# Causal linear attention: scores, value products and state cut to squares of 64 tokens

**Profile.** How to read it: one execution, slowest core, us unless ns; L and a number is a source line. 1 busy time by engine, 2 the same in 40 slices (tenths; PEclk the granted TensorE clock), 3 DMA queues, 4 the chain that set the end, 5 groups by cost and what they waited for, 6 DMA issues and landing times.

```text
span 337.4 us, 15259 instructions; the slowest of 8 cores (333.4 to 337.4 us)
## 1 busy us (share of the span) xinstructions
PE 319.4 (95%) x6409; PEld 269.1 (80%) x6409; DVE 244.4 (72%) x565; ACT 215.7 (64%) x463; POOL 155.0 (46%) x233
## 2 busy tenths in 40 slices
PE   8978999999999999999999999999999997899993
PEld 7866888788888888888888888888878775668873
DVE  4577678678778778878678878778759557666865
ACT  2535867767876876876776876776864693535340
POOL 3511547525636624735533744543737253035432
PEclk9999999999999999999999999999999999999998
DMA  7202200110200020100120100021700000000000
GB/s 121 103 2 96 67 3 4 33 53 16 67 4 2 33 66 5 65 4 2 35 65 4 65 4 16 22 65 17 208 6 4 0 3 2 4 2 2 1 3 31
DMA packets 4631, 11.00 MB, mean 33 GB/s; under 512 B 652, under 2 KB 2004, under 8 KB 4564
## 3 DMA queue, kind: packets, MB, share of 16 engines
q1 hardware_dynamic: 4032, 9.66, 9.4%
q10 hardware_dynamic: 532, 0.37, 0.9%
HBM read 9.76 MB, written 0.26 MB: 30 GB/s over the span
## 4 chain that ended last, share of the span: by engine, by line
PE 84%; DVE 5%; issue 5%; ACT 4%; POOL 2%; POOLq 0%; DVEq 0%; ACTq 0%
PE banks L520 11%; PE banks L669 11%; PE banks L491 11%; PE banks L591 7%; PE banks L606 7%; PE banks L599 6%; PE banks L649 6%; PE banks L540 4%; PE banks L624 3%; PE banks L568 3%; PE banks L615 3%; PE banks L656 3%; PE banks L556 2%; PE banks L475 2%; PE banks L573 2%
## 5 line engine op out<-in xcount | busy, mean ns | idle before, releaser
L1382 DVE TENSOR_TENSOR scores_masked<-banks,causal 128x1024 f32<-128x1024 f32 x88 | 103.8, 1219 | 24.2 <-PE banks L491 22.4
L1782 POOL TENSOR_TENSOR ln_rstd<-ln_var_eps,minus_half 128x2 f32<-128x2 f32 x22 | 15.5, 705 | 74.7 <-DVE ln_var_eps L1402 74.3
L520 PE MATMUL banks<-scores_masked,v_padded 128*32 128x128 f32 x1408 | 45.3, 274 | 1.6 <-issue 1.2
L669 PE MATMUL banks<-w_ffn,ff_feat 128*128 128x128 f32 x352 | 43.8, 276 | 0.4 <-ACT ff_feat L1138 0.4
L491 PE MATMUL banks<-phi_q_by_parity,phi_k 32*64 32x256 f32 (+1 forms) x1408 | 42.3, 334 | 1.4 <-DVE scores_masked L1382 0.5
L1056 ACT ACTIVATE lines_squares<-banks,b_qk 128x256 f32<-128x256 f32 x92 | 36.1, 474 | 10.4 <-PE banks L573 10.4
L669 PEld LDWEIGHTS banks<-w_ffn,ff_feat 128*128 128x128 f32 x352 | 41.3, 192 | 1.2 <-issue 0.6
L520 PEld LDWEIGHTS banks<-scores_masked,v_padded 128*32 128x32 f32 x1408 | 38.2, 110 | 3.1 <-issue 3.1
L1138 ACT ACTIVATE ff_feat<-banks,tables_by_feature 128x256 f32<-128x256 f32 x88 | 36.7, 479 | 5.5 <-PE banks L656 4.0
L491 PEld LDWEIGHTS banks<-phi_q_by_parity,phi_k 32*64 32x64 f32 x1408 | 27.7, 131 | 12.6 <-issue 4.4
L1073 ACT ACTIVATE phi_q<-banks 128x512 f32<-128x512 f32 x22 | 13.2, 598 | 35.9 <-PE banks L591 35.9
(11 more groups left out here) (155 smaller groups left out, 734.2 us busy)
## 6 DMA issues: line engine op xcount, KB each, us to landing
w_ffn<-packed_w_ffn SPq DMA_DIRECT2D x6, 512.0 KB, 4.0
layer_rows<-packed_layer_rows SPq DMA_DIRECT2D x5, 512.0 KB, 3.7
w_attn<-packed_w_attn SPq DMA_DIRECT2D x5, 256.0 KB, 2.6
x_in_tok<-x SPq DMA_DIRECT2D x4, 128.0 KB, 5.9
q_int<-packed_q_int SPq DMA_DIRECT2D x1, 384.0 KB, 5.4
lora_a<-packed_lora_a SPq DMA_DIRECT2D x1, 384.0 KB, 7.6
q_bias_rows<-packed_q_bias SPq DMA_DIRECT2D x1, 384.0 KB, 9.2
layer_rows<-packed_layer_rows SPq DMA_DIRECT2D x1, 320.0 KB, 8.0
```

Source lines behind the costliest of these rows:

```text
L520: ins = nc.tensor.matmul(attn_bank(f)[to:to + 32, CH * s:CH * s + CH], VP[:, buf, s, 8 * f + 2 * g + par, :], SM[:, f, g, 1 - s, :, par, : ...
L669: ins = nc.tensor.matmul(chunks("W2", t)[:, s, :], Y[:, t % 2, f, CH * s:CH * s + CH], WD[:, l, f, :], start=(first and s == 0 and f == ti ...
L1382: nc.vector.tensor_tensor(SM[:, f, 2 * pair:2 * pair + 2].rearrange("p g s h a i -> p g s (h a i)"), by_chunk_, MASK[:, :, :, :, :].rearra ...
```

**Old kernel.**

| what | before |
|---|---|
| time, median of 2 runs | 338.27 us (338.18 to 338.36) |
| span of the profiled execution, slowest core | 337.4 us |
| spans of the eight cores | 333.4 to 337.4 us |
| TensorE matmul busy (PE) | 319.4 us, 95%, 6409 instructions |
| weight loads (PEld) | 269.1 us, 80%, 6409 |
| VectorE (DVE) | 244.4 us, 72%, 565 |
| ScalarE (ACT) | 215.7 us, 64%, 463 |
| GpSimd (POOL) | 155.0 us, 46%, 233 |
| chain that ended last | PE 84%, DVE 5%, issue 5%, ACT 4%, POOL 2% |
| granted TensorE clock, mean | 0.996 to 0.999 of full |
| masks (L1382), 88 of 128x1024 | 103.8 us, 1219 ns each |
| score products (L491), 1408 records | 42.3 us |
| value products (L520), 1408 records | 45.3 us |

**Computes.**

```python
# six layers; 16 heads of 8 channels, 8 features a head, 128 channels, x of 4 x 1024 x 128 float32
q, k, v = proj(Wq), proj(Wk), proj(Wv)
Qp, Kp = phi(q), phi(k)      # exp(u - nrm), exp(-u - nrm), u = x @ omega
kv_pre = cumsum(Kc^T Vc) - Kc^T Vc ; ks_pre likewise   # state ahead of a chunk
scores = where(tril, Qc Kc^T, 0)
num = scores @ Vc + Qc @ kv_pre
den = scores.sum(-1) + Qc @ ks_pre
a = num / (den + 1e-6)
h1 = layernorm(out + a @ Wo + bo)
out = layernorm(h1 + relu(h1 @ W1 + bf1) @ W2 + bf2)
# then a quantised feed-forward of three blocks, and the outer norms and sums
```

**Patch.** All sixteen heads' scores are made in one round, only on the squares of 64 queries by 64 keys that lie on the diagonal: 32 products of 128 columns a task where there were 16 of 256 and 16 of 128. They fill banks 0 to 3 whole, and two masks of 128x1024 a task replace four of the same size. The value products contract over 64 keys into 32 output rows, 64 columns each (64 where there were 32 of 128 columns), and alternate between the two halves and two PSUM banks, which are now by half of the tokens and no longer by heads. What the first 64 tokens of a chunk give to the second 64 goes through the state instead: 32 state products of 64 columns where there were 16 of 128. The key-value products are as many, each with 64 columns for 32 (first half, and whole chunk). VectorE adds the state in one 128x256 product and two dependent 128x128 sums (four small operations before), and writes the values in two operations (one before). TensorE's AT now stands right behind the value projection; VectorE's order is mask, mask, divide, values. The host permutes tokens, and passes Wo twice, in two orders.

```diff
@@ -42,21 +42,21 @@
 ITERATIONS = range(-1, LAST)
 
 
-STEADY = [("AVM", 1, (4, 5)), ("HT", 2, (6,)), ("KT", 0, (7,)), ("SC0", 0, (0, 1, 2, 3)), ("XD", 3, (6,)),
-          ("W1b", 2, (5,)), ("T", 1, (4,)), ("W1a", 2, (7,)), ("VP", -1, (6,)), ("SC1", 0, (0, 1, 2, 3)), ("AT", 1, (4,)),
+STEADY = [("AVM", 1, (4, 5)), ("HT", 2, (6,)), ("KT", 0, (7,)), ("SC", 0, (0, 1, 2, 3)), ("XD", 3, (6,)),
+          ("W1b", 2, (5,)), ("T", 1, (4,)), ("W1a", 2, (7,)), ("VP", -1, (6,)), ("AT", 1, (4,)),
           ("QP", -1, (5,)), ("KP", -1, (7,)), ("W2", 2, (6,)), ("WO", 1, (4,)), ("LQK", -1, (0, 1, 2, 3)), ("KV", 0, (7,))]
...
@@ -224,9 +224,10 @@
         PK = sb("phi_k", [128, 2, 2, TOK])
         QE = sb("phi_q_by_parity", [128, 2, 8, 2, HALF])
         KTK = sb("phi_k_tok", [128, 2, CPT, 2, 128])
-        VP = sb("v_padded", [128, 2, CPT, HEADS, 32])
-        SM = sb("scores_masked", [128, 2, 4, CPT, 2, 2, HALF])
-        SF = sb("state", [128, 2, CPT, 2, 32])
+        VP = sb("v_padded", [128, 2, 2, CPT, HEADS, 32])
+        SM = sb("scores_masked", [128, 4, 2, CPT, 2, HALF])
+        SF = sb("state", [128, 2, CPT, 2, 2, 32])
+        KVM = sb("kv_of_own_head", [128, CPT, 2, 2, 32])
...
@@ -424,10 +429,11 @@
 
             return COL[:, COLUMNS[name] + n:COLUMNS[name] + n + 1]
 
-        def v_pair(buf, s, t, g):
-
-            heads = VP[:, buf, s, HT_ * t:HT_ * t + HT_, :].rearrange("p (a b) (q c) -> p a (b q) c", b=2, c=SLOT)
-            return heads[:, g, 0::3, :]
+        def v_pair(buf, s, f, g):
+
+            h = HT_ * f + 2 * g
+            heads = VP[:, buf, :, s, h:h + 2, :].rearrange("p x b (q c) -> p x (b q) c", c=SLOT)
+            return heads[:, :, 0::3, :]
...
 
-                def scores(t, f):
-
-
-
-                    step, buf = f"SC{f}", t % 2
-                    if f == 0:
-                        logits_read(pe, t, False)
-                        logits_read(pe, t, True)
-                    first, second = slice(0, HALF), slice(HALF, CH)
-
-                    def product(g, keys, s, halves, at, where):
-                        rg = slice(32 * g, 32 * g + 32)
-                        k = PK[rg, buf, f, CH * s + keys.start:CH * s + keys.stop]
-                        q = QE[rg, buf, 4 * f + 2 * s + halves.start:4 * f + 2 * s + halves.stop]
-                        return nc.tensor.matmul(P[where, g, CH * at:CH * at + CH * (halves.stop - halves.start)], k,
-                                                q.rearrange("p h a i -> p (h a i)"), start=True, stop=True,
-                                                skip_group_check=True)
-
-                    for g in range(4):
-                        if g % 2 == 0:
-                            claim(pe, step, t, slice(g, g + 2))
-                        product(g, first, 0, slice(0, 2), 1, first)
-                        product(g, second, 1, slice(0, 2), 0, second)
-                    for g in range(4):
-                        product(g, first, 1, slice(0, 1), 0, first)
-                        ins = product(g, second, 0, slice(1, 2), 2, second)
-                        if g % 2 == 1:
-                            ins.then_inc(scores_full, 1)
-
-                def attend_chunks(t, halves=range(2)):
+                def scores(t):
+
+
+
+                    buf = t % 2
+                    logits_read(pe, t, False)
+                    logits_read(pe, t, True)
+                    claim(pe, "SC", t)
+                    for f in range(2):
+                        for s in range(CPT):
+                            at = TOK * f + CH * s
+                            for g in range(4):
+                                rg = slice(32 * g, 32 * g + 32)
+                                for h in range(2):
+                                    keys = slice(CH * s + HALF * h, CH * s + HALF * h + HALF)
+                                    ins = nc.tensor.matmul(P[HALF * h:HALF * h + HALF, g, at:at + CH], PK[rg, buf, f, keys],
+                                                           QE[rg, buf, 4 * f + 2 * s + h].rearrange("p a i -> p (a i)"),
+                                                           start=True, stop=True, skip_group_check=True)
+                                if f == 1 and s == 1 and g % 2 == 1:
+                                    ins.then_inc(scores_full, 1)
+
+                def attend_chunks(t):
 
 
                     buf = t % 2
                     if t == 0:
                         pe.wait_ge(col_ready, 1)
                     emptied(pe, "VP", t)
-                    for f in halves:
-                        claim(pe, "AVM", t, slice(f, f + 1))
-                        pe.wait_ge(scores_masked, 4 * nth(t) - 2 + 2 * f)
+                    claim(pe, "AVM", t)
+                    pe.wait_ge(scores_masked, 2 * nth(t))
+                    for f in range(2):
                         for s in range(CPT):
+                            at = CH * f + HALF * s
                             for par in range(2):
                                 for g in range(4):
-                                    to = 32 * ((g + f) % 4)
-                                    ins = nc.tensor.matmul(attn_bank(f)[to:to + 32, CH * s:CH * s + CH],
-                                                           VP[:, buf, s, 8 * f + 2 * g + par, :], SM[:, f, g, 1 - s, :, par, :],
-                                                           start=(s == 0 and par == 0), stop=False, skip_group_check=True)
-                    if f == 1:
-                        ins.then_inc(chunks_done, 1)
+                                    for h in range(2):
+                                        own, to = slice(HALF * h, HALF * h + HALF), 32 * ((g + h) % 4)
+                                        ins = nc.tensor.matmul(attn_bank(h)[to:to + 32, at:at + HALF],
+                                                               VP[own, buf, 1, s, 8 * f + 2 * g + par, :], SM[own, g, f, s, par, :],
+                                                               start=(f == 0 and s == 0 and par == 0), stop=False,
+                                                               skip_group_check=True)
+                    ins.then_inc(chunks_done, 1)
 
                 def attend_state(t):
 
                     buf, opens = t % 2, t % NBLK == 0
-                    if not opens:
-                        emptied(pe, "KV", t - 1)
-                    pe.wait_ge(state_0, t + 1)
+                    pe.wait_ge(state_1, t + 1)
                     for s in range(CPT):
-                        if s == 0 and opens:
-                            continue
-                        for g in range(4):
-                            rg = slice(32 * g, 32 * g + 32)
-                            for f in range(2):
-                                to = 32 * ((g + f) % 4)
-                                state = SF[rg, buf, 0, f, :] if s else SF[rg, 1 - buf, 1, f, :]
-                                ins = nc.tensor.matmul(attn_bank(f)[to:to + 32, CH * s:CH * s + CH], state,
-                                                       PQ[rg, buf, f, CH * s:CH * s + CH], start=False, stop=True,
-                                                       skip_group_check=True)
+                        for f in range(2):
+                            at = CH * f + HALF * s
+                            for g in range(4):
+                                rg = slice(32 * g, 32 * g + 32)
+                                for h in range(2):
+                                    if opens and s == 0 and h == 0:
+                                        continue
+                                    to = 32 * ((g + h) % 4)
+                                    if h:
+                                        state = SF[rg, buf, s, 0, f, :]
+                                    else:
+                                        state = SF[rg, buf, 0, 1, f, :] if s else SF[rg, 1 - buf, 1, 1, f, :]
+                                    q = CH * s + HALF * h
+                                    ins = nc.tensor.matmul(attn_bank(h)[to:to + 32, at:at + HALF], state, PQ[rg, buf, f, q:q + HALF],
+                                                           start=False, stop=True, skip_group_check=True)
                     ins.then_inc(av_done, 1)
...
@@ -550,10 +553,11 @@
                         pe.wait_ge(consts, ALL_CONSTS)
                     emptied(pe, "VP", t)
                     for s in range(CPT):
-                        kv = half("KV", t)[:, 64 * s:64 * s + 64].rearrange("p (f c) -> p f c", f=2)
                         for f in range(2):
+                            kv = half("KV", t)[:, CH * s:CH * s + CH].rearrange("p (x f c) -> p x f c", x=2, f=2)
                             for g in range(4):
-                                ins = nc.tensor.matmul(kv[32 * g:32 * g + 32, f, :],
+                                ins = nc.tensor.matmul(kv[32 * g:32 * g + 32, :, f, :]
```

(179 more changed lines are left out.)

60 lines of the change are left out of this document (23 added, 37 removed).

**Forecast.** TensorE was taken to bound the 18 even iterations of about 12.2 us; +0.35 us each made +6 us, less about 4 us given back in the first iteration and unrolled end: 340 us forecast, range 330 to 348 us.

**After the run.** Change in run time: +13.8%.

The changed kernel took 385.44 us (median of 2 runs, 385.40 to 385.48) against 338.27 us, a ratio of 1.138 (95% interval 1.130 to 1.145). It is 47.2 us slower; 340 us was forecast, in a range of 330 to 348.

The account below looks back on a forecast made before the run.

Parts of the forecast that it names:

- Scores 0.6 us shorter: TensorE's scores in an even iteration: one round of 4096 columns, about 1.05 us where two rounds took 1.67 us.
- Value products 1.1 to 1.5 us, but little of that arrives, since h_normed holds TensorE up: TensorE's value products, 1.79 us before: half the column time, twice the records; only 0 to 0.1 us gained an iteration.
- State on VectorE about 1.0 us for 0.91: VectorE's state update in an even iteration: three dependent steps, about 1.0 us where it took 0.91 us.
- State products 0.6 to 0.75 us: TensorE's state products in an even iteration: from 0.60 us to between 0.6 and 0.75 us.
- A new wait of 0.9 us at AT: TensorE reaches AT after 3.65 us, but masks and division end at 4.5 to 4.6 us: about 0.9 us wait.
- +0.35 us an iteration: Sum over one even iteration: -0.6 - 0.05 + 0.1 + 0.9 us; 18 of them to +6 us.
- twice the records: Value products, 1.79 us before: half the column time left but double the records, expected at 1.1 to 1.5 us.
- About 4 us given back at the start and the end: First iteration and unrolled end: half the masks and shorter scores give back about 4 us.

**Why the prediction was wrong.**

The forecast was 340 us and the result 385.4 us. The main cause of the slowdown is TensorE waiting for its instructions, not for data. The change makes 376 records of products an iteration where there were 280 (one float32 product leaves two records), and the new ones are short and stand together. TensorE's waits named issue, for which the profile shows nothing that it waited for, rose from 1.7 to 35.0 us. They stand about 125 records apart, or two or three times that; 125 records with their weight loads are what one packet of the instruction queue holds, and nearly every stall ends 2.2 to 2.9 us behind the start of a packet. With the value products widened to 128 columns, 64 records a task fewer and the same column time and tiles, the kernel took 350.8 us: 34.6 of the 47.2 us were gone. (That run leaves out the second head's own values.) The other way, the old kernel with its value and state products merely cut in two took 396.1 us and showed the same stalls. With as many records added to the old kernel among long products, TensorE had no stalls in the even iterations (its 395.5 us were the added work, 2.65 us a task). With all weights transferred at the start the changed kernel took 387.9 us, and its even iterations still stalled for 0.3 to 0.8 us. It is records in a dense stretch that stall.

The forecast's steps:

- *Scores 0.6 us shorter.* Right: 1.67 to 1.13 us.
- *Value products 1.1 to 1.5 us, but little of that arrives, since h_normed holds TensorE up.* Right: 1.48 us, then a wait of 0.30.
- *State on VectorE about 1.0 us for 0.91.* Right: 1.08 us from its start to its end.
- *State products 0.6 to 0.75 us.* Too small: 0.85 us without a stall (in the run with wide value products), 1.66 us in the changed kernel with one. They had half the columns each, and I scaled by columns; 64 records took 13 ns each even so. The key-value products, 0.29 to 0.58 us, were left out.
- *A new wait of 0.9 us at AT, the turning of the divided attention by feature.* It came, at 0.59 us. Moving the division between the masks took it away and gave as much back for the values: 351.6 against 350.8 us on the kernel with wide value products.
- *+0.35 us an iteration.* Without stalls that was not far off: 12.85 us against 12.28 with wide value products, so +0.57; over 18 iterations that is 10 of the 12.5 us by which that run was slower than the old kernel. In the changed kernel it was +1.3 us, of which about 0.6 is stall, and several iterations took 14 to 20 us.
- *The step that failed:* "twice the records" was priced only by the time of the products. The sum had no term for how fast TensorE gets its instructions. In the stalled even iterations about 125 records took 3.3 us, stall included; the old kernel's densest stretch of that length, key-value products to state products, took 3.4 us in the iteration shown, without a stall, and the new one's, from within the value products to within the state products, 2.7 us. The difference is the stall of 0.58 us.
- *About 4 us given back at the start and the end.* Did not come: one iteration near the end took 17.6 us for 14.1, with two such stalls, 1.45 and 0.94 us.
- *The clock* was taken as full. Behind the two longest stalls it was 0.50 of full for 4.6 and 6.5 us; the mean over the span fell from 0.996 or more to 0.952 to 0.980. By 0.953 for the slowest core that is up to 18 us (0.047 of 384) of work lost. An estimate from the run with wide value products: TensorE was busy 19.3 us less there (304.2 for 323.5), of which the value products make some 7 us (0.32 us in each of 22 tasks), so some 12 us are the clock's. How much the stalls alone would cost at full clock was not run.

The range failed with the same step: its upper end allowed for longer products and waits for data, and none of those could reach 385 us.

**What to carry to other kernels.**

Count TensorE's instructions as well as its columns, and by stretches: here some 125 records (each with its weight load) needed about 3.3 us, 26 ns a record over such a stretch, and where a change packs a whole such piece closer than that, shorter products gain nothing. Where two cuts give the same columns, take the one with fewer and wider products, and put long products between short ones. Look also at how near the kernel before is to such a limit: its densest 125 records took 3.4 us in the iteration shown, where the changed kernel's stalled pieces took 3.3 us, and its busy shares showed nothing of that. Its few waits named issue (1.7 us in all) were a hint at most, as the one looked at stood behind a late packet and not behind a dense stretch.

**What the runs showed of the hardware that was not expected.**

- TensorE's instructions came in packets of 16.3 KB (68 for 1.11 MB), and stalls ended 2.2 to 2.9 us (once 3.5) after the start of a packet, whose own transfer took about 1 us. The Trainium skill's page "Runtime: NRT & Kernel Launch", section "Instruction fetch mechanics", says that an engine streams its instructions in blocks of 16 KiB, 256 instructions, and that crossing a block is "mostly hidden". The trace bears out the size (about 250 products and weight loads a packet). In dense stretches the crossing was not hidden: 0.4 to 1 us in nearly every iteration of the changed kernel, and up to 4.6 us with the DMA engines 82% busy.
- Towards the end of an idle stretch of TensorE of 2.7 us the granted clock fell to 0.50, and stayed there for 6.5 us of work. Such a stall is then paid twice.
- The second of VectorE's two operations for x_normed_cur, 128x128, took 0.82 us for the usual 0.34 while GpSimd made h_feat_lo at the same time (164.77 and 164.78 us). So it did 14 times in the changed kernel, each time with GpSimd's operation beside it for 0.72 us; in the kernel before, where the two overlap for 0.16 us at most, it never did. TensorE did not wait for it here, GpSimd's next operation did by 0.16 us, and it was not tried by itself.
